# Kernel: a unit's two value products moved between the next unit's two keyed score visits, with the full-array products in one block

**Profiler page.** One profiled execution on the slowest core, in us unless ns is written; L12 is line 12 of the kernel. 1 busy time (PEld: TensorE's weight loads), 2 busy tenths in 40 slices (PEclk: granted clock), 3 DMA queues, 4 the chain that ended last, 5 costly groups with the idle time before them and its releaser, 6 DMA issues.

```text
span 288.9 us, 10146 instructions
## 1 busy us (share of the span) xinstructions
PE 245.2 (85%) x3817; PEld 171.5 (59%) x3817; DVE 218.6 (76%) x456; ACT 216.0 (75%) x399; POOL 136.2 (47%) x286
## 2 busy tenths in 40 slices
PE   1837668998899888998999899998999798888995
PEld 1523445766667566575666666676666465555865
DVE  7887786997878878888889999898997777312323
ACT  5317277896978869789788887888879688899940
POOL 8350723835446154473765838557276163430500
PEclk9985999999999999999999999999999999999999
DMA  6085975543445435453234423334223200000112
GB/s 199 13 191 139 232 149 146 149 113 90 129 120 145 122 82 133 113 136 85 67 108 106 121 58 84 103 96 115 58 74 100 58 5 6 3 2 0 36 51 60
DMA packets 34223, 27.44 MB, mean 95 GB/s; under 512 B 4904, under 2 KB 33920, under 8 KB 34176
## 3 DMA queue, kind: packets, MB, share of 16 engines
q1 hardware_dynamic: 32678, 25.54, 34.2%
q10 hardware_dynamic: 1498, 1.26, 1.8%
HBM read 6.46 MB, written 1.06 MB: 26 GB/s over the span
## 4 chain that ended last, share of the span: by engine, by line
PE 41%; ACT 20%; DVE 12%; issue 12%; POOL 7%; DMA 4%; SPq 1%; ACTq 1%; POOLq 0%; DVEq 0%
PE all_ps L473 8%; PE all_ps L538 6%; ACT probs L751 6%; ACT normed L717 5%; PE keyed_ps L524 5%; POOL parts L1144 4%; PE score_ps L499 4%; PE all_ps L585 4%; PE all_ps L574 3%; PE all_ps L559 3%; DVE rest L934 3%; DVE neg_max L942 3%; ACT parts L731 2%; DVE normed L919 2%; PE all_ps L463 2%
## 5 line engine op out<-in xcount | busy, mean ns | idle before, releaser
L942 DVE TENSOR_REDUCE neg_max<-score_ps 128x8 f32<-128x1024 f32 x96 | 117.3, 1222 | 19.5 <-PE score_ps L499 18.6
L751 ACT ACTIVATE probs<-keyed_ps 128x1024 f32<-128x1024 f32 x96 | 98.4, 1025 | 21.3 <-PE keyed_ps L524 16.8
L538 PE MATMUL all_ps<-probs,values 128*32 128x128 f32 x1536 | 54.6, 277 | 0.8 <-ACT probs L751 0.5
L538 PEld LDWEIGHTS all_ps<-probs,values 128*32 128x32 f32 x1536 | 37.9, 109 | 17.5 <-issue 8.6
L524 PE MATMUL keyed_ps<-stack_q,stack_k 64*128 64x128 bf16 x768 | 37.9, 217 | 8.0 <-ACT probs L751 6.1
L499 PE MATMUL score_ps<-stack_k,stack_q 62*128 62x128 bf16 x768 | 38.2, 219 | 5.3 <-issue 2.5
L1129 POOL CAST max_parts<-neg_max 128x16 bf16<-128x16 f32 x48 | 9.9, 206 | 65.2 <-DVE neg_max L942 65.2
L524 PEld LDWEIGHTS keyed_ps<-stack_q,stack_k 64*128 64x128 bf16 x768 | 23.5, 94 | 18.7 <-ACT probs L751 14.2
L499 PEld LDWEIGHTS score_ps<-stack_k,stack_q 62*128 62x128 bf16 x768 | 23.9, 95 | 15.8 <-issue 10.4
L1112 POOL TENSOR_TENSOR rstd<-var_eps,minus_half 128x4 f32<-128x4 f32 x24 | 24.4, 1017 | 18.2 <-DVE var_eps L907 18.0
L473 PE MATMUL all_ps<-normed_t,w_qk 128*128 128x512 f32 x48 | 28.9, 696 | 0.0
(11 more groups left out here) (112 smaller groups left out, 404.0 us busy)
## 6 DMA issues: line engine op xcount, KB each, us to landing
stack_q<-parts SPq DMA_DIRECT2D x72, 128.0 KB, 2.5
stack_k<-parts SPq DMA_DIRECT2D x66, 128.0 KB, 2.9
gate<-gate_d SPq DMA_DIRECT2D x16, 128.0 KB, 3.2
stack_q<-max_rows SPq DMA_DIRECT2D x96, 4.0 KB
xs<-in_x_dram SPq DMA_DIRECT2D x4, 256.0 KB, 3.2
cs<-in_ctx_dram SPq DMA_DIRECT2D x4, 256.0 KB, 4.3
out_dram<-xs SPq DMA_DIRECT2D x8, 128.0 KB, 1.8
stack_k<-parts ACTq DMA_DIRECT2D x6, 128.0 KB, 3.2
```

Source lines behind the costliest of these rows:

```text
L538: mm = pe.matmul(ps[QUAD * a:QUAD * (a + 1), c * T:(c + 1) * T], values[:, u // PER % STACKS, u % PER * PAIRS + CP * c + a, 2 * e:2 * e + ...
L751: act.activation(probs[:, n % 3, :], keyed_ps[:, :, :].rearrange("t e n -> t (e n)"), ACT.Exp, scale=float(D) ** -0.5).then_inc(probs_read ...
L942: dve.tensor_reduce(neg_max[:, u % 2, :, CP * c:CP * (c + 1)], score_ps[:, :, :].rearrange("t e (a k) -> t e a k", k=T), AX.X, ALU.max, ne ...
```

**Timings so far.**

| | us |
| --- | --- |
| median of 3 runs | 290.88 (288.31 to 292.39) |
| the profiled execution: its time | 290.73 |
| its span | 288.9 |
| busy TensorE (PE) | 245.2 (85%) |
| busy VectorE (DVE) | 218.6 (76%) |
| busy ScalarE (ACT) | 216.0 (75%) |
| busy GpSimd (POOL) | 136.2 (47%) |
| one row maximum (L942), 96 of them | 1.22 each |
| one exponential (L751), 96 of them | 1.03 each |
| a K move (`stack_k<-parts`), median from issue to landing | 2.9 |

**Reference program.**

```python
def _L0(x_q, x_kv, t_vec, ...):                      # CROSS0
    q = _ada_ln(x_q, t_vec, Wss_q, bss_q) @ Wq + bq
    k, v = split(_ada_ln(x_kv, t_vec, Wss_kv, bss_kv) @ Wkv + bkv)
    attn = softmax(einsum('bqhd,bkhd->bhqk', q, k) / sqrt(dh))
    return x_q + einsum('bhqk,bkhd->bqhd', attn, v) @ Wp + bp

def _L1(x, c, context, ...):
    q, k, v = split(modulate(_ln(x), shift_a, scale_a) @ W_qkv + b_qkv)      # SELF1
    x = x + gate_a * (softmax(q k^T * scale) v @ W_proj + b_proj)
    q_c, (k_c, v_c) = _ln(x) @ W_qc + b_qc, split(_ln(context) @ W_kvc + b_kvc)   # CROSS1
    x = x + softmax(q_c k_c^T * scale) v_c @ W_cproj + b_cproj
    h = gelu(modulate(_ln(x), shift_m, scale_m) @ W_mlp1 + b_mlp1) @ W_mlp2 + b_mlp2
    return x + gate_m * h
```

**Change tried.** TensorE's tick begins with a keyed visit and a score visit, then both value products of the unit before, then the second pair of visits; all full-array products (transposes, projections, output) follow in one block, where before they stood in two places. `turn_attn` and `divide` move a tick later, as do `project_out` and `add_branch`. The parts of a front are spread over four ticks (steps -8 to -5), and the orders of the other engines are changed to fit: VectorE's two row maxima of a tick have only `norm_stats` between them, and the copy of the maxima stands behind both. The MLP's ticks are altered. No function's own work changes, and the computation is the same.

The list in `at_tick`, which assigns the banks, is reordered in the same way as TensorE's program and is left out here.

```diff
--- before.py
+++ after.py
@@ -193,10 +193,10 @@
 
         FIRST = -6
         LAST = 57
-        UP_AT = (41, 42, 44, 44, 44, 45, 46, 46, 48, 48, 49, 50, 51, 52, 52, 53)
-        DOWN_AT = (49, 50, 51, 51, 53, 54, 55, 56)
+        UP_AT = (41, 42, 43, 44, 45, 46, 46, 47, 49, 49, 50, 50, 53, 53, 53, 53)
+        DOWN_AT = (49, 50, 51, 51, 52, 52, 54, 54)
         GELU_AT = (48, 49, 51)
-        ADD_AT = (50, 52, 52, 52, 53, 53, 53, 54)
+        ADD_AT = (50, 51, 52, 52, 53, 53, 54, 54)
         ACT_NORMS = (0,)
         FOLD_AT = (-1, 4, 6)
 
...
@@ -379,20 +379,18 @@
                 else:
                     sp.dma_start(w2[:, :, :], L1_xcond_W_mlp2.rearrange("(c p) n -> p c n", p=H)).then_inc(loaded["w2"], 16)
             for tick in range(FIRST, LAST):
-                g = attention(front(tick, -6))
+                g = attention(front(tick, -5))
                 if g is not None:
                     move_parts(g, 0, True)
-                g = attention(front(tick, -6))
+                    move_parts(g, 1, False)
+                g = attention(front(tick, -4))
                 if g is not None:
                     move_parts(g, 1, True)
-                g = attention(front(tick, -4))
-                if g is not None:
-                    move_parts(g, 1, False)
-                g = attention(front(tick, -8))
-                if g is not None:
-                    move_parts(g, 0, False)
                 if unit(tick + 2):
                     move_max(tick + 2)
+                g = attention(front(tick, -6))
+                if g is not None:
+                    move_parts(g, 0, False)
                 if 0 <= tick - FIRST - 0 < 7:
                     load_later(tick - FIRST - 0)
                 if tick == 0:
@@ -597,44 +595,43 @@
             scores(0, 0)
             scores(0, 1)
             for tick in range(FIRST, LAST):
-                if unit(tick - 1):
-                    attend(tick - 1, 1)
+                if unit(tick):
+                    keyed_scores(tick, 0)
                 if unit(tick + 3) and tick + 3 > 0:
                     scores(tick + 3, 0)
+                if unit(tick - 1):
+                    attend(tick - 1, 0)
+                    attend(tick - 1, 1)
                 if unit(tick):
-                    keyed_scores(tick, 0)
+                    keyed_scores(tick, 1)
+                if unit(tick + 3) and tick + 3 > 0:
+                    scores(tick + 3, 1)
                 if unit(tick + 2):
                     turn_max(tick + 2)
-                g = front(tick, -8, 1)
-                if g is not None and g > 1:
-                    transpose_normed(g, 1)
+                if unit(tick - 2):
+                    turn_attn(tick - 2)
+                if unit(tick - 3):
+                    project_out(tick - 3)
                 if tick == 1:
                     gates()
-                if unit(tick - 2):
-                    project_out(tick - 2)
-                g = front(tick, -9)
+                g = front(tick, -8)
                 if g is not None and g > 1:
                     transpose_normed(g, 0)
-                g = attention(front(tick, -7))
-                if g is not None:
-                    project_qk(g, 1)
-                if unit(tick - 1):
-                    turn_summed(tick - 1)
-                if unit(tick):
-                    keyed_scores(tick, 1)
                 for n in range(B // 2):
                     if DOWN_AT[n] == tick:
                         mlp_down(n // 2, n % 2)
-                if unit(tick + 3) and tick + 3 > 0:
-                    scores(tick + 3, 1)
-                g = attention(front(tick, -8))
+                g = attention(front(tick, -7))
                 if g is not None:
                     project_qk(g, 0)
-                g = attention(front(tick, -7))
+                g = front(tick, -7, 1)
+                if g is not None and g > 1:
+                    transpose_normed(g, 1)
+                g = attention(front(tick, -6))
+                if g is not None:
+                    project_qk(g, 1)
+                g = attention(front(tick, -5))
                 if g is not None:
                     project_v(g)
-                if unit(tick - 1):
-                    turn_attn(tick - 1)
                 for n in range(MLP * B // PER):
                     if UP_AT[n] == tick:
                         mlp_up(n // MLP, n % MLP)
@@ -643,8 +640,8 @@
                 for s in range(LAYERS):
                     if FOLD_AT[s] == tick:
                         fold_bias(s)
-                if unit(tick):
-                    attend(tick, 0)
+                if unit(tick - 1):
+                    turn_summed(tick - 1)
                 if -3 <= tick < 0:
                     keep_busy(10)
 
@@ -801,40 +798,38 @@
             copy_values(0)
             clear_values(1)
             for tick in range(FIRST, LAST):
+                if unit(tick):
+                    exponentials(tick, 0)
                 if unit(tick - 1):
                     copy_summed(tick - 1)
-                if unit(tick):
-                    exponentials(tick, 0)
-                g = front(tick, -9)
-                if g is not None:
-                    modulate(g, 0, True)
-                g = attention(front(tick, -7))
-                if g is not None:
-                    first_part(g, 1)
-                g = front(tick, -8, 1)
-                if g is not None:
-                    modulate(g, 1, True)
-                g = front(tick, -8, 1)
-                if g is not None:
-                    modulate(g, 1, False)
+                g = attention(front(tick, -4))
+                if g is not None:
+                    copy_values(g)
+                g = front(tick, -7)
+                if g is not None:
+                    modulate(g, 0, False)
                 if unit(tick):
                     exponentials(tick, 1)
                 if tick in GELU_AT:
                     activate_hidden(GELU_AT.index(tick))
-                g = front(tick, -10)
+                if unit(tick - 2):
+                    copy_attn_t(tick - 2)
+                g = front(tick, -9)
                 if g is not None and g > 1:
                     normalise_act(g, 0)
-                g = attention(front(tick, -8))
+                g = front(tick, -8)
+                if g is not None:
+                    modulate(g, 0, True)
+                g = attention(front(tick, -7))
                 if g is not None:
                     first_part(g, 0)
-                if unit(tick - 1):
-                    copy_attn_t(tick - 1)
-                g = attention(front(tick, -7))
-                if g is not None:
-                    copy_values(g)
-                g = front(tick, -9)
-                if g is not None:
-                    modulate(g, 0, False)
+                g = front(tick, -7, 1)
+                if g is not None:
+                    modulate(g, 1, True)
+                    modulate(g, 1, False)
+                g = attention(front(tick, -6))
+                if g is not None:
+                    first_part(g, 1)
                 if tick == -2:
                     clear_values(2)
                 for n in range(MLP * B // PER):
@@ -1041,31 +1036,34 @@
             row_max(0, 1)
             fill_stack(2)
             for tick in range(FIRST, LAST):
-                g = front(tick, -10)
+                if unit(tick - 2):
+                    divide(tick - 2)
+                if unit(tick + 3) and tick + 3 > 0:
+                    row_max(tick + 3, 0)
+                g = front(tick, -9)
                 if g is not None and g > 1:
                     norm_stats(g, 0)
                 if unit(tick + 3) and tick + 3 > 0:
-                    row_max(tick + 3, 0)
-                if unit(tick - 2):
-                    add_branch(tick - 2)
+                    row_max(tick + 3, 1)
+                if unit(tick + 2):
+                    copy_max_rows(tick + 2)
+                if unit(tick - 3):
+                    add_branch(tick - 3)
                 if tick == 1:
                     copy_gates()
-                if unit(tick + 2):
-                    copy_max_rows(tick + 2)
-                if unit(tick - 1):
-                    divide(tick - 1)
                 g = attention(front(tick, -7))
                 if g is not None:
+                    leave_rest(g, 0)
+                g = attention(front(tick, -6))
+                if g is not None:
                     leave_rest(g, 1)
-                if unit(tick + 3) and tick + 3 > 0:
-                    row_max(tick + 3, 1)
-                g = front(tick, -9, 1)
-                if g is not None and g > 1:
-                    normalise(g, 1)
                 for n in range(B // 2):
                     if ADD_AT[n] == tick:
                         add_mlp(n)
-                g = front(tick, -10, 1)
+                g = front(tick, -8, 1)
+                if g is not None and g > 1:
```

(123 more changed lines are left out.)

**Estimate beforehand.** TensorE was taken to bound the kernel, VectorE close behind. Sum: 290.9 - 3 (ticks) + 3 (K moves) + 1.5 (tail) - 3.5 (evener fronts) = 289, rounded to 288.5 us for waits that may go besides; range 279 to 297.

**Outcome.** Change in run time: +24.4%.

The changed kernel takes 361.2 us (359.84 to 362.95, 4 runs) against 290.6 us of the kernel before in the same comparison; the ratio is 1.244, 95% interval 1.233 to 1.254. The profiled execution took 362.95 us, its span is 361.1 us.

What follows compares the result with a forecast made beforehand.

Steps and rivals of the forecast that it cites:

- no clear change the likeliest: Whole kernel: within 2% of the time before, chance 0.43; faster by over 2% 0.33, slower by over 2% 0.24.
- The K moves: SyncE's last three K moves, behind the late maxima copy, land with nothing to spare: 0.3 us at each of 10 fronts, 3 us.
- A second step: VectorE between its row maxima: about 0.55 us idle in three ticks of four; tick 4.35 us, gain 3 us in 46 ticks.
- the spread fronts: Heavy ticks: evener fronts give back 3 to 4 us, entered as 3.5 us in the sum.
- one passage between array shapes less: TensorE's tick: with fewer way-out waits, and if that alone counted, 0.25 to 0.4 us less, 12 to 18 us over 46 ticks.
- A shorter wait for the way out: TensorE's tick: most short waits for the way out go, as its results have a tick more; no separate size.
- The slowest case that was put: K moves 1 us late at every front, VectorE's gap not overlapped at all: tick 4.6 us, time about 298 us.

**Why the prediction was wrong.**

I forecast 288.5 us, in a range of 279 to 297 us, with no clear change the likeliest; 361.2 us were measured, 1.244 times the time of the kernel before. The main cause is the queue of SyncE, which issues the moves of Q, K and the maxima one after another: the last DMA moves of K for each group of four units are issued too late. TensorE waits 1.6 to 3.6 us for them at each group, and its clock is lower behind most of these waits: at or near half for some 6 us behind the one that was read closely. The kernel before with SyncE's new order alone took 337.9 us against 289.6, so this order costs 48 us by itself. With the last three K moves of each group left out, the changed kernel took 322.3 us, 39 us less. Of the 33 us that are then left over the kernel before, 25 us are longer waits of TensorE, most of them for VectorE and ScalarE. I put them down to the new order of the work; only parts of that were tried, and TensorE's own new order was not tried apart from the rest.

**The K moves: the place was right, the backlog was left out.** The prediction counted three issues (1.89 us) and the landing (2.9 us) behind the copy of the row maxima, found that this left nothing to spare, and put down 0.3 us for each of 10 groups, 3 us in all. This is the step that failed: measured were waits of 1.6 to 3.6 us, 25.7 us over ten, nearly nine times the 0.3 us each, and the slower clock besides. The prediction had SyncE issue in order, but it counted nothing that stands in the queue ahead of the maxima's move. The row in front of those three moves is longer: Q's first part stood behind the move of the maxima of the tick before, and Q's late parts and K's first part had to go out as well. The trace shows 18 DMAs back to back at about 0.6 us, 12.6 us for a row that had to fit into about two ticks. At the group that was read closely, the copy ended at 141.9 us and the move that waits for it went out at 145.5 us: 3.6 us of backlog, and TensorE waited 3.2 us. I had priced the last entries of a queue and not its backlog. Moving Q's first three moves ahead of the wait for the maxima, an edit of three lines, brought the time from 361.2 to 330.9 us. Those moves had been ready while SyncE, in the changed kernel, sat idle for the copy of the maxima, 91.7 us of 240 us in all.

The Trainium skill, "DMA: Bandwidth & Descriptors", section "Issuing engines are not separate DMA queues", says that initiating DMAs on several engines saves only the initiating sequencer's time, "which is usually small relative to the DMA itself". One issue agrees with that here (0.6 us against 2.8 us to landing). A row of 18 took 12.6 us, though, and there the time of the issues set when the last move landed.

**The clock: a term that was missing.** The prediction used durations at full speed throughout, as the clock was 1.00 in the middle before. In the changed kernel, at the group that was read closely, TensorE did nothing for 3.2 us, and the granted clock was then 0.50 (1.2 GHz) in the next 3.4 us and 0.55 in the 2.8 us behind; the two value products took 1.93 us there and not 1.08. Behind eight of the ten waits for K the clock was below full speed; behind two, of 1.6 and 1.9 us, it was 1.00. Over the whole kernel TensorE was busy for 265.9 us with the same instructions, against 245.2 before; with the late K moves left out it was 245.1 us again. So about 21 us of TensorE's busy time hang on K's late landing. The Trainium skill, "TensorE: Matmul & The Clock Gate", Part 1, gives two states of this clock gate, 1.2 GHz after idling and 2.4 GHz when busy. The 0.50 and 1.00 of these rows agree with it, and a mean such as 0.55 is then a mixture of both.

**VectorE: bounded by its work, not by its order.** A second step failed. The prediction added up 3.7 to 4.0 us of VectorE's work and 0.55 us of idle time between the row maxima, less what overlaps, to a tick (the time of one unit) of 4.35 us. It took for granted that the first row maximum of a tick starts as soon as its scores stand. In the order of VectorE's program it stands behind `leave_rest` (what the first bf16 part of Q or K leaves over), which waits for ScalarE's first part, which waits for a projection in the one late block of TensorE. With the late K moves left out, a tick took 5.0 us, and TensorE still waited 15.0 us for row maxima in 200 us, 8.0 us for a PSUM bank that the late copy of the maxima frees, and 9.8 us for exponentials; before, in 168 us, it was 2.5 us for exponentials and none for the first two. ScalarE waited 14.8 us for GpSimd's offsets in front of a normalisation there, where none of its time was lost at that place in the middle of the kernel before; that this is what delays the exponentials is read from the order of its program and was not tried alone. The three waits of TensorE sum to 32.8 us against 2.5 us; its other waits fell from 10.7 to 5.5 us, so that 25 of the 33 us by which that kernel was slower are accounted for. The rest was not traced. In the changed kernel with Q's first moves put ahead, moving `leave_rest` between the row maxima took the wait for row maxima from 14.5 to 1.6 us but brought only 4.5 us, as a bank wait of 9.3 us and a longer wait for K took its place; the same edit without Q's moves put ahead showed no difference (359.2 us). With Q's moves ahead, copying the maxima before the second row maximum brought about 4 us (327.3 against 330.9 us).

**The gains were not there.** The prediction gave the spread fronts 3 to 4 us and reckoned with one passage between array shapes less in each tick. TensorE's busy time with the late K moves left out equals that of before to 0.1 us, so the regrouping shows no saving in busy time; what the spreading of the fronts gave was not tried apart. A shorter wait for the way out did come: the waits for the divided result and for its transpose's copy, 2.0 and 2.4 us in 168 us before, are gone from TensorE's list. That goes with the extra tick, and it is small beside the new waits.

**The range.** The slowest case that was put, 298 us, had K land 1 us late at every group. It took no queue and no order of work to hold up more than that. With 4.42 us a tick on an engine that was about 90% busy, a wait of 1.6 to 3.6 us once in four ticks was not absorbed.

**What to carry to other kernels.**

When a change makes a signal later on which an in-order queue waits, count the whole row that is queued behind it until the last entry is needed, and compare it with the time between; the DMA engines may be more than half idle (a busy share of 0.28 to 0.35 from 72 to 240 us here) while the issuing queue is the bound. Put what is ready ahead of what is waited for. In each engine's order, look for an instruction that waits for the end of another engine's block and stands before the one on which the next visit depends. And a wait on TensorE can cost more than itself: here the work behind every wait of over 3 us ran at about half the clock.

**What was not expected of the hardware.**

The profile called the decisive wait "issue", for which it had no releaser; only the time of the last K issue (148.6 us) plus its landing (3.0 us) named it, and leaving those moves out removed it. A single 3.2 us gap of TensorE was followed by about 6 us at or near half clock, so by my estimate it cost about as much again in slower work. Shorter gaps were not safe either: behind one of 1.9 us (scores at 243.9 us) the clock was 0.50, and behind another of 1.9 us (175.9 us) it was 1.00. What makes the difference is not shown.
